# The end of attention and the routing, rewritten

## The diff under test

- TensorE adds the residual: an identity matmul of the tile `hx` (the row with its router scores beside it) opens the projection's accumulation. VectorE takes its moments from PSUM, and ScalarE copies the rows from there.
- The router's weights are centred once at the start (`rwc_sb`), so that logits need no subtraction of the mean.
- The class rows are routed with the last image, as a third tile, and the base of each expert enters the rank by a matmul. The position is summed straight into whole numbers, and ScalarE negates the top logit.
- The values of group 6 go to a PSUM bank of their own. The class key's product is split in four, one for each head.
- VectorE adds the turned maxima to the queries from PSUM; the copy by ScalarE and the addition by GpSimd are gone.
- The last two steps and what follows them are written out for each engine instead of coming from `PLAN`. Five matmuls (four before) keep TensorE busy ahead of the experts.

The diff, cut to its core:

```diff
+        hx = sb("hx", [P, TILES, CE])
+        h1, h1_x = hx[:, :, 0:C], hx[:, :, C:CE]
...
-        PLAN = [[] for _ in range(STEPS + 2)]
+        PLAN = [[] for _ in range(STEPS)]
...
-            PLAN[4 * b + 3 - late] += [("ct", b)]
-        for n in range(GROUPS):
+            PLAN[4 * b + 3] += [("ct", b)] * (not late)
+        for n in range(GROUPS - 2):
             PLAN[min(2 * n + 4, n + 9)] += [("pv", n)]
         for b in range(B - 2):
             PLAN[4 * b + 9] += [("pj", b)]
-            PLAN[4 * b + 10] += [("lg", b)]
-            PLAN[4 * b + 11] += [("rk", b)]
-        PLAN[16] = [("pj", B - 2)] + PLAN[16]
-        PLAN[17] += [("lg", B - 2), ("pj", B - 1), ("rk", B - 2), ("pj", B), ("lg", B - 1), ("rk", B - 1), ("lg", B),
-                     ("rk", B), ("cn", 0)]
+            PLAN[4 * b + 10] += [("lg", b)] * (b == 0)
+            PLAN[4 * b + 11] += [("rk", b)] * (b == 0)
 
         in_ring = [task for task in FIRST + sum(PLAN, []) if task[0] not in ("pv", "lg")]
         SPARE = {task: bank[RING[i % len(RING)]] for i, task in enumerate(in_ring)}
-        VALUES = bank[4]
+        SPARE["nt", GROUPS - 1], SPARE["ct", B - 1] = (bank[RING[(len(in_ring) + i) % len(RING)]] for i in range(2))
+        VALUES = [bank[4]] * GROUPS
+        VALUES[GROUPS - 2] = SPARE["ct", B - 1]
+        SPARE["pj", 2], SPARE["rk", 1] = SPARE["nt", GROUPS - 1], SPARE["pj", 1]
+        SPARE["pj", 3], SPARE["pj", 4], SPARE["rk", 2], SPARE["rk", 3] = bank[0:4]
+        SPARE["cn", 0] = SPARE["rk", 1]
+        PEXP = [HALVES * (b + 1) for b in range(B - 1)] + [TILES]
 
...
+        def routed_tiles(b):
+
+            return HALVES * b, HALVES if b + 1 < B else LATE
...
-                pool.tensor_scalar(mean_x[0:m, t, :], rw_sum[0:m, :], mv1[0:m, t, 0:1], None, ALU.mult)
-                then(pool.tensor_scalar(dev_x[0:m, t, :], tok_x[0:m, t, 0:E], std1[0:m, t:t + 1], None, ALU.mult))
-                pool.tensor_tensor(h1_x[0:m, t, :], dev_x[0:m, t, :], mean_x[0:m, t, :], ALU.add).then_inc(h1x_ready, 1)
+                pool.tensor_scalar(h1_x[0:m, t, :], tok_x[0:m, t, 0:E], std1[0:m, t:t + 1], None, ALU.mult)\
+                    .then_inc(h1x_ready, 1)
...
                 pool.wait_ge(pos_ready, b + 1)
+                pool.wait_ge(prob_ready, b + 1)
                 pool.wait_ge(rstd2_ready, b + 1)
                 pool.wait_ge(row_ids, 2)
+                pool.wait_ge(rows_ready, b + 1 if b + 1 < B else B + 1)
                 if b == 0:
                     pool.wait_ge(empty_out, 16 * (E + 1))
-                for i in range(n):
-                    scatter(t + i, m)
+                for i in range(t, t + n):
+                    scatter(i, P if i < CLS else B)
...
-            def queries_over(n):
-
-                pool.wait_ge(nm_ev, n + 1)
-                pool.tensor_tensor(qa[:, n, 0:N], nm_turned[:, n % 2, :], q_sb[:, n, 0:N], ALU.add).then_inc(qa_ready, 1)
-
-            work = {"nt": queries_over, "v": values_made, "pj": row_deviations, "rk": send_rows}
-            for step in range(len(PLAN)):
+            work = {"v": values_made, "pj": row_deviations, "rk": send_rows}
+            for step in range(END):
                 for n in range(GROUPS):
                     if step == key_step(n):
                         class_key_over(n)
                 for kind, n in PLAN[step]:
                     if kind in work:
                         work[kind](n)
+
+            send_rows(1)
+            row_deviations(2)
+            row_deviations(3)
+            send_rows(2)
+            send_rows(3)
...
+            pe.wait_ge(rout_w_in, 16 * 3)
+            for t in range(2):
+                last = mm(bank[6][0:KH, 300:300 + E], k[0:KH, K_ONE:K_ONE + KH], rw_sb[:, t, :], t == 0, t == 1)
             last.then_inc(vcls_mm, 1)
...
-                if n:
-                    pe.wait_ge(ot_ready, n)
+                free = n if VALUES[n - 1] is VALUES[n] else n - 1
+                if free > 0:
+                    pe.wait_ge(ot_ready, free)
+                dst = VALUES[n]
                 for j in range(HALVES):
                     for q in range(HG):
                         h = g * HG + q
-                        mm(VALUES[q * HP:(q + 1) * HP, 0:S], v_sb[:, b, j, h, :], pt[:, h, j, :], j == 0, False)
-                mm(VALUES[:, 0:S], vcls[:, g, :], qa[:, n, :], False, True).then_inc(pv_mm, 1)
+                        mm(dst[q * HP:(q + 1) * HP, 0:S], v_sb[:, b, j, h, :], pt[:, h, j, :], j == 0, False)
+                for q in range(HG):
+                    last = mm(dst[q * HP:(q + 1) * HP, 0:S], vcls[:, g, q * HP:(q + 1) * HP], qa[:, n, :], False, True)
+                last.then_inc(pv_mm, 1)
+
+            def first_residual(b, dst):
+
+                t, n, m = tiles(b)
+                pe.wait_ge(h1x_ready, 1 + min(t + n, CLS))
+                mm(dst[0:m, 0:n * CE], ident[0:m, 0:m], hx[0:m, t:t + n, :].rearrange("p i c -> p (i c)"), True, False)
 
             def project(b, dst):
                 if b < B:
                 for i in range(n):
                     for g in range(G):
                         lhs, m = (ot[:, b, g, i * P:(i + 1) * P], P) if b < B else (ot[:, :, g, N], B)
-                        last = mm(dst[0:m, i * CE:(i + 1) * CE], lhs, wproj_sb[:, g, :], g == 0, g == G - 1)
+                        last = mm(dst[0:m, i * CE:(i + 1) * CE], lhs, wproj_sb[:, g, :], False, (i, g) == (n - 1, G - 1))
                 last.then_inc(proj_mm, 1)
 
             def rank(b, dst):
 
-                t0, n, m = tiles(b)
+                t0, n = routed_tiles(b)
+                out = dst[:, 0:n * E]
+                mm(out, one_bf[0:1, :], base_bf[:, 0:n, :], True, False)
+                for t in range(t0):
+                    mm(out, one_bf[:, :], chosen[:, t, :].unsqueeze(1).broadcast_to([P, n, E]), False, False)
                 pe.wait_ge(chosen_ready, b + 1)
-                for i in range(n):
-                    for before in range(t0 + i):
-                        mm(dst[0:m, i * E:(i + 1) * E], one_bf[:, 0:m], chosen[:, before, :], before == 0, False)
-                    last = mm(dst[0:m, i * E:(i + 1) * E], tri_bf[0:m, 0:m], chosen[0:m, t0 + i, :], t0 + i == 0, True)
+                for t in range(t0, t0 + n):
+                    m, at = (P, (t - t0) * E) if t < CLS else (B, (t - t0) * E)
+                    last = mm(dst[:, at:at + E], tri_bf[0:m, :], chosen[0:m, t, :], False, t == t0 + n - 1)
+                    for i in range(t - t0 + 1, n):
+                        mm(dst[:, i * E:(i + 1) * E], one_bf[:, :], chosen[:, t, :], False, False)
                 last.then_inc(rank_mm, 1)
 
             def count(_, dst):
                 "xt": (turn_tokens, xt1_ev), "v": (values_of, v_ev),
                 "q": (lambda n, dst: queries_or_keys("q", n, dst), q_ev),
                 "k": (lambda n, dst: queries_or_keys("k", n, dst), k_ev),
-                "nt": (turn_maxes, nm_ev),
+                "nt": (turn_maxes, qa_ready),
                 "cs": (class_scores, cexp_ready), "ct": (class_turn, cp_ev),
-                "pj": (project, h2_ready), "rk": (rank, place_ready),
-                "cn": (count, slots_ready),
+                "pj": (project, rows_ready), "rk": (rank, place_ready),
             }
             last_turns = []
 
                     before, m = last_turns[-len(RING)]
                     pe.wait_ge(work[before][1], m + 1)
                 last_turns.append((kind, n))
+                if kind == "pj":
+                    first_residual(n, SPARE[kind, n])
                 work[kind][0](n, SPARE[kind, n])
 
             pe.wait_ge(wvx_ev, 1)
             for task in FIRST:
                 spare(*task)
-            for step in range(len(PLAN)):
+            for step in range(END):
                 attention(step)
                 if step == 1:
                     pe.wait_ge(attn_w_in, 16)
-                    pe.wait_ge(consts_bf, 2)
+                    pe.wait_ge(consts_bf, 3)
                 for task in PLAN[step]:
                     if task[0] == "pv":
                         values(task[1])
                         spare(*task)
 
 
-            keep_warm(4, VALUES[:, :])
+            attention(STEPS - 2)
+            spare("nt", GROUPS - 1)
+            spare("ct", B - 1)
+            values(GROUPS - 3)
+            attention(STEPS - 1)
+            first_residual(2, SPARE["pj", 2])
+            values(GROUPS - 2)
+            pe.wait_ge(rows_ready, 2)
+            rank(1, SPARE["rk", 1])
+            values(GROUPS - 1)
+            project(2, SPARE["pj", 2])
+            for b in (3, 4):
+                first_residual(b, SPARE["pj", b])
+            for b in (3, 4):
+                project(b, SPARE["pj", b])
+            rank(2, SPARE["rk", 2])
+            rank(3, SPARE["rk", 3])
+            count(0, SPARE["cn", 0])
+            keep_warm(5, bank[4][:, :])
...
-            def maxes_turned(n, src):
-
-                act.wait_ge(nm_t, n + 1)
```

(210 more changed lines are left out.)

34 lines of the change are left out of this document (12 added, 22 removed).

## The program it belongs to

```python
h = tok(x, ...)                                    # 3 levels of patches, interpolated, mixed: [4, 256, 192]
h = concatenate([cls_tok, h], axis=1)              # [4, 257, 192]
h = h + attn(layernorm(h))                         # softmax(q k^T * scale) v @ w_proj + b_proj
# the layer of experts, on n = layernorm(h):
route = softmax(n @ router_w + router_b)           # 8 experts
max_prob, max_ind = max(route), argmax(route)
for e in range(8):
    out += where(max_ind == e, silu(n @ w1[e]) * (n @ w2[e]) @ w3[e], 0)
h = h + out.astype(bfloat16) * max_prob
```

## Baseline

| | before |
|---|---|
| median of 3 runs | 201.44 us (200.56 to 203.33) |
| the profiled execution's own time | 200.28 us |
| span of the profile | 198.4 us |
| TensorE busy | 169.6 us, 85% of the span |
| VectorE busy | 106.6 us, 54% |
| ScalarE busy | 68.2 us, 34% |
| GpSimd busy | 63.2 us, 32% |
| first load of a slot's rows, on the chain of waits | 133.88 to 135.90 us |

### Its profile

How to read it: one execution, slowest core, us unless ns; L and a number is a source line. 1 busy time by engine, 2 the same in 40 slices (tenths; PEclk the granted TensorE clock), 3 DMA queues, 4 the chain that set the end, 5 groups by cost and what they waited for, 6 DMA issues and landing times. The chain is left out here.

```text
span 198.4 us, 3443 instructions
## 1 busy us (share of the span) xinstructions
PE 169.6 (85%) x1150; PEld 115.1 (58%) x1150; DVE 106.6 (54%) x362; ACT 68.2 (34%) x189; POOL 63.2 (32%) x107
## 2 busy tenths in 40 slices
PE   7999999989989999999898557178899999999820
PEld 3989896877657565676555324033366666655410
DVE  6779344493743656459976588774233333332200
ACT  2130133036465563344645501130333333333300
POOL 6787772141332222124233050650002211111130
PEclk9999999999999999999999996559999999999985
DMA  5971000599999999993010010111213998000000
GB/s 189 266 177 16 5 7 3 152 268 249 252 261 212 238 411 409 409 407 131 0 44 0 0 40 3 42 43 41 63 41 67 367 353 313 12 23 20 21 30 0
DMA packets 18094, 27.69 MB, mean 140 GB/s; under 512 B 2251, under 2 KB 14141, under 8 KB 18074
## 3 DMA queue, kind: packets, MB, share of 16 engines
q1 hardware_dynamic: 16258, 24.68, 41.8%
q0 software_dynamic: 1632, 2.07, 4.0%
q10 hardware_dynamic: 184, 0.69, 1.0%
HBM read 18.51 MB, written 9.11 MB: 139 GB/s over the span
## 5 line engine op out<-in xcount | busy, mean ns | idle before, releaser
L1355 DVE TENSOR_REDUCE nmax<-psum 128x2 f32<-128x512 f32 x32 | 20.4, 685 | 10.2 <-PE psum L629 10.2
L612 POOL DMA_INDIRECT out<-area,y_row x10 | 9.9, 991 | 49.5 <-DVE area L1525 49.5
L629 PE MATMUL psum<-wup_sb,area 64*128 64x512 f32 (+1 forms) x64 | 24.3, 629 | 0.6 <-ACT area L1028 0.6
L1112 ACT ACTIVATE area<-psum 128x512 f32<-128x512 f32 x32 | 17.2, 598 | 20.0 <-PE psum L629 20.0
L505 POOL DMA_INDIRECT area<-pix,idx_sb x22 | 21.5, 976 | 7.3 <-issue 6.0
L629 PE MATMUL psum<-heads 32*128 32x256 f32 x256 | 18.5, 399 | 3.5 <-DVE nmax L1355 2.1
L629 PE MATMUL psum<-heads,wqk_sb 96*128 96x257 f32 (+1 forms) x80 | 19.5, 371 | 0.6 <-ACT heads L1028 0.5
L1028 ACT ACTIVATE area<-psum 128x256 f32<-128x256 f32 (+5 forms) x26 | 12.8, 494 | 17.8 <-PE psum L940 10.5
L1516 DVE TENSOR_TENSOR area<-area,psum 128x512 f32<-128x512 f32 x10 | 6.9, 687 | 21.7 <-ACT area L1177 16.1
L629 PE MATMUL psum<-w_sb,wup_sb 128*128 128x192 f32 x80 | 17.8, 376 | 0.0
L629 PEld LDWEIGHTS psum<-heads 32*128 32x128 f32 x256 | 12.1, 183 | 7.9 <-issue 6.7
(11 more groups left out here) (182 smaller groups left out, 282.8 us busy)
## 6 DMA issues: line engine op xcount, KB each, us to landing
routed_rows<-empty SPq DMA_DIRECT2D x8, 882.0 KB, 13.5
wup_sb<-wup SPq DMA_DIRECT2D x8, 768.0 KB, 14.8
w_sb<-w SPq DMA_DIRECT2D x8, 384.0 KB, 16.7
heads<-wup SPq DMA_DIRECT2D x4, 768.0 KB, 5.4
heads<-w SPq DMA_DIRECT2D x4, 384.0 KB, 6.4
area<-routed_rows SPq DMA_DIRECT2D x8, 98.0 KB, 2.0
k<-consts ACTq DMA_DIRECT2D x1, 660.5 KB, 4.0
wqk_sb<-wqk SPq DMA_DIRECT2D x1, 384.0 KB, 6.6
```

What stands on the lines that cost most here:

```text
L612: pool.indirect_dma_start(out=out, out_offset=bass.IndirectOffsetOnAxis(ap=y_row[:, i:i + 1], axis=0), in_=y[:, i, :], in_offset=None, bou ...
L629: return pe.matmul(dst, lhs, rhs, start=first, stop=last)
L1112: act.activation(pt[:, h, :, 0:N], T_BANK[head][:, :].rearrange("p (j n) -> p j n", j=HALVES), ACT.Exp).then_inc(pt_ready, 1)
L1355: dve.tensor_reduce(nmax[:, head // HG % 2, :, head % HG], S_BANK[head][:, :].rearrange("p (i n) -> p i n", i=HALVES), AX_X, ALU.max, nega ...
```

## Forecast, written ahead of the run

It took a serial chain, not one engine, to bound the kernel around the change; -2.2, -0.5 and -0.2 us make -2.9, from 201.4 to 198.5, taken as 198.2 us for fewer handovers, range 195.8 to 200.8.

## Timing with the edit

Run time went down by 2.6%.

The changed kernel takes 195.77 us (median of 4 runs, 195.34 to 196.15) against 201.12 us before: ratio 0.9735, 95% interval 0.9706 to 0.9764. The span of the profile fell from 198.4 to 193.4 us. Some executions come out over 1.5% above the fastest of the same kernel; ratios leave them out and medians do not, so the ratio counts where the two disagree, and of the kernel that the table further down calls "after, old residual, one bank" 194.94 and 195.12 us remain.

The account below looks back on a forecast made before the run.

Parts of the forecast that it names:

- The last image's projection starts near 117.5 us (-2.2): End of attention, TensorE: this projection, at 119.68 us before, starts near 117.5, -2.2 us with a 1 us slip included.
- The slip of 1 us: Second image: ScalarE's row copy, about 0.6 us, precedes the small exponential TensorE's next turn needs; everything behind slips about 1 us.
- The bank frees the round of values that started at 111.74 us: End of attention: with a second value bank this round begins without the normalisation of the group before it; no separate size.
- Residual matmuls and the split class product cancel out: Attention steps ahead of the end: the residual matmuls and the class product split in four cancel, no net change.
- The residual addition of 0.55 us leaves VectorE: VectorE: the change takes away the residual addition of 0.55 us, listed among what it removes.
- Full clock for the last image's projection (-0.5): TensorE, less idle, keeps its full clock, so this projection takes 1.6 us and not 2.15, -0.5 us.
- 9.9 us from its end to the last scatter (10.1 before): From the last image's projection's end to the last scatter: 9.9 us against 10.1, three tiles eating up shorter operations, -0.2 us.
- the prediction's worst case: First expert slots: warming matmuls end well before rows land, TensorE's clock falls, gain lost, 205.6 us; slower by over 2%: 0.05.
- The sum of -2.9 us: Whole kernel: -2.2, -0.5 and -0.2 us together, taking the measured 201.4 us to 198.5.
- The range's lower end, 195.8 us: Whole kernel: fastest end of the predicted range 195.8 to 200.8 us; faster by over 2% had a chance of 0.37.

Follow-up runs that it names:

- after, old residual, one bank: Changed kernel with VectorE adding the residual again and the last but one group's values back in the common PSUM bank: median 197.19 us; 194.94 and 195.12 us kept.

## Looking back

### Why the prediction was wrong

The main cause of the measured gain lies between the end of the last row maximum and the last scatter: 28.10 us before, 23.77 after, -4.33 of the -5.0 us by which the two profiles differ. The largest part of it that a run shows is the second value bank: with one bank in the changed kernel the stretch took 26.11 us (+2.34), and 26.05 against 22.89 (+3.16) where VectorE adds the residual. The other parts, each put back alone in the changed kernel: with the class rows' projection behind the third image's rank 24.95 us (+1.18), with the maxima copied by ScalarE and added by GpSimd 24.29 (+0.52), with the residual on VectorE 22.89 (-0.88, a loss in the change). What remains was not separated by a run; the traces show VectorE's work there both shorter and in another order.

The bank is not enough by itself. A bank for the last group's values, put into the kernel before with these values ahead of the third image's projection, gave 200.99 us, ratio 0.9998 (0.9966 to 1.0030), and with VectorE taking the last image's residual ahead of the third image's choice 201.48 us, ratio 1.0028 (0.9992 to 1.0064): there the last image's residual started 2.75 us earlier and the last scatter no earlier, because the class rows' projection waited on TensorE behind a rank that waited for VectorE's choice. With that projection moved ahead too it was 200.44 us, ratio 0.9989 (0.9954 to 1.0023), and VectorE was busy for 6.36 of the 7.00 us from the last projection's start to the last image's choice (3.59 of 5.55 in the changed kernel). So the bank gains where what follows can take the rows sooner. In those three kernels the last group had the bank; in the changed one the last but one group has it, and the kernel before with that bank alone was not run.

- **"The last image's projection starts near 117.5 us (-2.2)": this step failed.** It started at 114.70 us, -4.98. Counted from the end of the last row maximum it is 15.86 us before and 12.32 after, -3.54. Three things were missing. The last maximum itself came 1.44 us earlier. The slip of 1 us, from ScalarE's row copy ahead of the small exponential, was counted in full: TensorE's turn of the maxima did start 2.08 us after the last maximum and not 1.34, but the shorter way of the maxima won that back, and the last scores started 4.52 us after it against 4.63. And the bank was counted at the wrong round of values (next point).
- **The bank frees the round of values that started at 111.74 us, the last but one group's:** true of the code, and that round starts 6.46 us after the last maximum instead of 7.92. But with one bank in the changed kernel it starts at 6.64 us, so nearly all of this comes from VectorE, which there normalises the group ahead sooner (done at 108.88 us and not at 111.60, which was just ahead of ScalarE's exponentials, done at 111.65). What the bank gives lies one round later, where the prediction named no wait: the last group's values start 12.35 us after the last maximum before, 10.57 with one bank in the changed kernel, 8.23 with two. That the work behind must be able to take this gain was not seen either.
- **"Residual matmuls and the split class product cancel out" in attention: not so.** The stretch from the first to the last maximum took 55.73 us before (55.64 to 55.66 in the three kernels made from it) and 54.97 after, and 54.62 with the residual back on VectorE. The identity matmuls cost 0.35 us there, and something else brings 1.1 us. The old maxima leave it at 54.87, so it is not their way. The traces point to the class product: from the first value matmul to the scores behind it a round took TensorE 1.64 us before and 1.44 after, 0.20 less with 1.07 and 1.08 us for the value matmuls themselves, and five such rounds lie ahead of the last maximum, 1.0 us. The split was not tried alone.
- **"The residual addition of 0.55 us leaves VectorE"** was counted as a gain, and it is a loss. With the residual back on VectorE the kernel took 193.65 us (ratio 0.9639, 0.9575 to 0.9703) against 195.77 (0.9735). On the chain this is 0.88 us behind the last maximum and 0.35 us ahead of it, as the identity matmuls of 0.94 and 1.26 us stood on it; the first slot's clock, back at full, makes 1.66 us of the difference.
- **Full clock for the last image's projection (-0.5) and 9.9 us from its end to the last scatter (10.1 before):** right. The projections of last image and class rows took 2.39 us together, and VectorE's moments at 116.35 to the scatter at 126.15 us make 9.80, against 10.06.
- **The clock in the first expert slot** stood only in the prediction's worst case, as a loss that would turn the result. It happened, at 1.66 us (4.70 against 3.04 us). With two warming matmuls more it was gone, and 0.90 us of it were left at the start of the last output DMA. It also hid what other parts are worth: with the class rows' projection behind the third image's rank the last scatter came 1.5 us later and the time stayed at 195.84 us, as the up matmuls were back at 3.04 us.
- **The sum and the range.** The sum of -2.9 us is little more than half of the -5.35 us of the medians. By the profiles, which differ by 5.0 us, what it lacked is 1.3 us of the chain from the last maximum to the last projection, 1.4 us by which that maximum came earlier (0.7 of it in the start, which varies by itself), 0.8 us behind the last output DMA, which varies too, and against these 1.66 us of clock. The range's lower end, 195.8 us, lies just above the 195.77 measured, but only because the first slot's clock cost 1.66 us that the sum did not have; without that luck the time would lie clearly below the range.

The Trainium skill, "PSUM — Partial Sum Buffer", section "Summary: rules for kernel authors", tells to let a matmul target a different bank while another engine reads PSUM. The traces agree for the pair in question: with one bank the last values started at 113.06 us, behind VectorE's last read of the bank, and with two at 110.61, while VectorE had yet to normalise what they would have overwritten.

### What to carry to other kernels

A second buffer at the end of a chain is worth what the consumers behind it can take: before counting its gain, find the round that waits for it once everything else has moved, follow the rows it frees to the last instruction and look for a task that stands in program order behind an unrelated wait. Work taken off a busy engine is no gain if it is put on the one that the same chain waits for. And time a chain by two marks inside it, as here the last maximum and the last scatter, since a clock that dips or recovers behind it can hide its gain, here 1.66 us of it.

### What the runs showed of the hardware

- TensorE's clock fell around a short gap in well filled work. In the changed kernel the granted clock was 0.50 at 120 to 125 us, 0.91 at 125 to 130, 1.00 in the gap of 1.93 us at 128.80 and 0.64 over the 4.70 us of the up matmuls, and only its profile, with that gap ahead of the first slot, had slow up matmuls; with 0.95 to 1.73 us idle in five other kernels they took 3.04 us. The Trainium skill, "TensorE: Matmul & The Clock Gate", section "What's actually happening", names two states of the clock, 1.2 and 2.4 GHz; stretches of 0.50 and 1.00 agree, and the values between them can be read as means over a change.
- The start varies by itself. The first row maximum started anywhere from 46.86 to 49.60 us in seven kernels that do the same up to there; in the latest of them TensorE's clock was granted at 0.97 over the first 50 us and its first pick of runs took 5.45 us, 4.24 in an early one.
- From the start of the last output DMA to the end of the span the profiles show 6.3 to 8.2 us, with no engine busy once GpSimd has issued it, for the same last instructions. By the spans alone (191.9 and 193.2 us) the bank would have been worth 1.3 us where the starts of the last output DMA lie 3.2 us apart.
